# The small steps of two attention blocks, given two chains with a PSUM bank each and spread over the batch by a table of places

## The chip, the cores and the metric

One core of one Trainium2 chip runs the whole program in one launch. The time is that of one execution on the device, in microseconds (us). The kernel was timed three times; what counts is the median. Engines: PE is TensorE (PEld its weight loads), DVE is VectorE, ACT is ScalarE, POOL is GpSimd, and SP issues most of the DMAs.

## The reference

The input `x` is 8 sequences (the "batches" below) of 512 tokens with 128 channels. Four residual blocks follow each other:

```python
x = x + attn_a(layernorm(x))     # rotary positions, causal, 16 heads of 8 channels, softmax
x = x + ffn(layernorm(x))        # 8 experts (128 -> 512 -> 128, relu), the best 2 of 8 per token, weighted
x = x + attn_b(layernorm(x))     # hyperbolic: log map of the input, exp map of q and k, full softmax
x = x + ffn(layernorm(x))        # the same experts again

# attn_b, per head: the maps are scalings of a row by a function of its norm
h = log_map0(x)                  # arcsinh(n)/n * x
q, k, v = heads(h @ wq.T + bq), heads(h @ wk.T + bk), heads(h @ wv.T + bv)
q, k = exp_map0(q), exp_map0(k)  # sinh(n)/n * row
logits = -(q @ k.T - q_time * k_time.T) / sqrt(8)      # q_time = sqrt(1 + |q|^2)
out = softmax(logits) @ v @ wo.T + bo
```

All matrix products are to fp32 accuracy; the kernel writes q and k as three bfloat16 parts each, so that one bfloat16 matmul over stacked parts gives a score.

## The kernel before, in words

Attention a, experts, attention b, experts run one after the other. An attention runs over the 8 batches, and every batch is two *halves* of 8 heads each. In a half two streams of work are interleaved:

- **exps** ("e", 32 in a half): a score matmul with keys on the partitions (L1350 in `prob_unit`; in attention a a mask matmul follows, L1353), the exponential by ACT (L661), and after each four of them the weighted sum of the values on PE (L1366).
- **scores for the row maxima** ("s"): a score matmul with queries on the partitions (L1332, L1335 for the mask), and the row maximum by DVE (L1161). The maxima are those of the *next* half: an exp needs its row's maximum inside its operand. So when a half's last maximum is there, PE transposes all of them (L1324), DVE splits them into three bfloat16 parts (`maxparts`, L1169 to L1173), SP writes these by three DMAs into the rows of the operand (`max_rows`, L444), and only then may the next half's first exp matmul start.

PSUM has eight banks: three for the scores (s), three for the exps (e), one for the weighted sum (`outT`), and one, `misc`, for everything else.

Everything else are the *small steps*: what comes after a batch's exps (`POST`: transposes of the output oT0 to oT3, its projection, the second layernorm, the router's logits, the ranks of the tokens within their experts, and the scattering of the records by POOL), and what comes before a batch's scores (`PREP`: layernorm, projections, in a the rotation, in b the log map, the norms, square, root, sinh; then `PREP_END`, the transposes hypT0 to hypT3; then `split` into the three parts, by POOL, `write_parts` to DRAM and `stack` back into the operands, by SP). Each small step is a matmul or transpose into `misc`, a reading of it by ACT or DVE, and some DVE work; the next step's matmul waits until `misc` was read.

Nothing is scheduled at run time. `order` writes one list per half out by hand, and PE, ACT and DVE each walk that same list in order. Exps stand evenly over the half, scores over its first 60% (a) or 65% (b), and small steps evenly from 20% to 95 or 100%. `first_order` holds POST and the value projection (for the first half, with hypT0 to hypT3 of the next batch in its first 16%), `second_order` holds the ranks and the whole of PREP for the batch after the next. On DVE the small work is cut into `Pieces`; up to three pieces follow each maximum, and `reach` first issues all that is left of a step before it passes the next name:

```python
def reach(self, name):
    self.some(1000)
    if self.needs == name:
        self.needs = next(self.flow, "end")
```

SP's queue in a batch b: load the expert rows of batch b+2 (attention b), write the parts of b+1, stack them, the maximum rows of this batch's second half, and those of the next batch's first half. POOL's: split of b+1, second rstd of b-1, rows and rstd of b+2, the scatter of b-1, the sinh series of b+2. Before the first batch a *prologue* prepares batch 0 alone, splits it on DVE, and then runs a pass of scores without exps, in which batch 1 is prepared.

## Time and profile before

| | us |
|---|---|
| three runs | 1716.86, 1719.59, 1720.38 |
| median | 1719.59 |
| the profiled execution: its own time | 1718.08 |
| its span, first to last instruction | 1716.2 |

The profile is of one execution. A busy share says how long an engine had an instruction running; matmuls are pipelined, and their ends are modelled, so that PE's busy time is an upper figure for its work. The granted clock of PE is 1.00 at 2.4 GHz and 0.50 at 1.2 GHz; a stretch with a figure between has some of both. In the span, attention a takes about 0 to 582 us, the experts up to 739, attention b up to 1526, the experts again up to 1690, and the rest is the last sum and the output. An idle time is put down to the one who ended it.

### The profile page before, as it was taken

The numbers are of one execution on the slowest core, as the hardware profiler recorded it, in microseconds if no ns is written. First come the engines' busy times: TensorE is split into PE (matmuls) and PEld (weight loads), VectorE is DVE, ScalarE is ACT, GpSimd is POOL, SyncE is SP. The second block draws the span as 40 slices with busy tenths as digits, with TensorE's granted clock in tenths as the row PEclk, the third lists the DMA queues.
The fourth block names the chain that finished last, engine by engine and source line by source line (L and its number), as shares of the span: only waits on it lengthen the run. The fifth ranks groups of instructions, "written<-read, shape, count | busy, mean of one in ns | idle before, by whom it ended". The sixth has DMA issues, their size and how long they took to land.

```text
span 1716.2 us, 32285 instructions
## 1 busy us (share of the span) xinstructions
PE 1254.5 (73%) x8814; PEld 709.1 (41%) x8913; DVE 1112.9 (65%) x3236; ACT 782.1 (46%) x1814; POOL 503.9 (29%) x465
## 2 busy tenths in 40 slices
PE   2668888788887299923677768686868688719993
PEld 1334445444453299921212222232323132219993
DVE  4656766777673566634766858686868687256764
ACT  0145445454454044311456565656565565604431
POOL 3101321321312255431313141414233321224551
PEclk9989998998999599965799989898989899959996
DMA  3322202201200288702111111120202020017885
GB/s 116 116 81 77 73 32 78 88 30 64 88 14 14 89 238 242 209 27 96 41 58 48 51 53 59 46 65 31 79 14 97 14 85 14 14 57 219 244 249 159
DMA packets 114824, 148.83 MB, mean 87 GB/s; under 512 B 17255, under 2 KB 84079, under 8 KB 114524
## 3 DMA queue, kind: packets, MB, share of 16 engines
q1 hardware_dynamic: 85256, 82.75, 15.1%
q10 hardware_dynamic: 20736, 47.49, 10.3%
q0 software_dynamic: 8704, 17.06, 2.8%
q8 instruction: 59, 0.97, 0.3%
q14 instruction: 69, 0.57, 0.1%
HBM read 99.69 MB, written 48.07 MB: 86 GB/s over the span
## 4 chain that ended last, share of the span: by engine, by line
PE 50%; DVE 23%; issue 11%; ACT 5%; POOL 4%; DMA 3%; SPq 2%; another core or an unknown queue 1%; ACTq 1%; DVEq 1%; POOLq 0%
DVE negmax L1161 10%; PE ps L1366 9%; PE ps L1528 8%; PE ps L1541 8%; PE ps L1350 6%; PE ps L1332 5%; ACT shared L661 2%; PE ps L1388 2%; PE ps L1467 2%; DVE stats L836 1%; PE ps L1449 1%; PE ps L1335 1%; PE ps L1353 1%; PE ps L1454 1%
## 5 line engine op out<-in xcount | busy, mean ns | idle before, releaser
L661 ACT ACTIVATE shared<-ps 128x512 f32<-128x512 f32 (+3 forms) x1024 | 498.1, 520 | 445.2 <-PE ps L1353 226.8
L1161 DVE TENSOR_REDUCE negmax<-ps 128x1 f32<-128x512 f32 (+3 forms) x864 | 536.4, 662 | 157.2 <-PE ps L1335 69.2
L1332 PE MATMUL ps<-stacks 128*128 128x512 bf16 (+3 forms) x964 | 310.9, 359 | 111.8 <-DVE negmax L1161 64.4
L1350 PE MATMUL ps<-stacks 128*128 128x512 bf16 (+3 forms) x986 | 331.7, 362 | 56.0 <-ACT shared L661 46.6
L1366 PE MATMUL ps<-shared,vones 128*16 128x512 f32 (+3 forms) x2048 | 248.4, 559 | 17.5 <-ACT shared L661 11.0
L1332 PEld LDWEIGHTS ps<-stacks 128*128 128x128 bf16 x1024 | 99.7, 100 | 306.5 <-DVE negmax L1161 217.6
L528 POOL TENSOR_TENSOR rstd<-var_eps,neghalf 128x4 f32<-128x4 f32 x32 | 33.0, 1030 | 543.9 <-DVE var_eps L846 543.9
L632 POOL DMA_INDIRECT expert_rows<-shared,row_ids x144 | 141.2, 981 | 174.8 <-DVE shared L1274 139.5
L1350 PEld LDWEIGHTS ps<-stacks 128*128 128x128 bf16 x1024 | 102.5, 103 | 216.4 <-ACT shared L661 117.0
L575 POOL DMA_INDIRECT expert_lists<-rec_out,slots x128 | 127.5, 996 | 155.5 <-DVE rec_out L1126 118.8
L1528 PE MATMUL ps<-shared 128*128 128x128 f32 x1152 | 157.9, 282 | 13.9 <-ACT shared L771 13.9
L776 ACT ACTIVATE shared<-ps,shared 128x128 f32<-128x128 f32 x288 | 90.2, 364 | 163.6 <-PE ps L1528 147.8
L1541 PE MATMUL ps<-w,shared 128*128 x1152 | 153.5, 277 | 0.0
L1528 PEld LDWEIGHTS ps<-shared 128*128 128x128 f32 x1152 | 144.8, 197 | 15.7 <-ACT shared L771 15.7
L1541 PEld LDWEIGHTS ps<-w,shared 128*128 128x128 f32 x1152 | 141.4, 193 | 0.3
L1261 DVE TENSOR_SCALAR shared<-ps,shared 128x128 f32<-128x128 f32 x288 | 87.7, 346 | 64.8 <-PE ps L1528 63.4
L1353 PE MATMUL ps<-cbf 128*128 128x128 bf16 x512 | 111.3, 228 | 11.4 <-DMA stacks<-maxparts 8.5
L1335 PE MATMUL ps<-cbf 128*128 128x128 bf16 x512 | 101.7, 226 | 2.4 <-issue 0.7
L1366 PEld LDWEIGHTS ps<-shared,vones 128*16 128x16 f32 x2048 | 34.7, 96 | 96.2 <-issue 49.7
L1271 DVE TENSOR_TENSOR shared<-ps,shared 128x128 f32<-128x128 f32 x144 | 41.9, 291 | 47.5 <-PE ps L1541 46.3
L1520 PE MATMUL ps<-const,shared 128*128 128x128 f32 x144 | 40.2, 279 | 42.7 <-DMA shared<-expert_lists 21.7
L329 POOL TENSOR_TENSOR work<-work,parts 128x1024 f32<-128x1024 f32 (+1 forms) x14 | 43.4, 3102 | 83.9 <-ACT work L735 71.7
(190 smaller groups left out, 1450.6 us busy)
## 6 DMA issues: line engine op xcount, KB each, us to landing
shared<-in_wstream ACTq DMA_DIRECT2D x144, 322.0 KB
part_blocks<-parts SPq DMA_DIRECT2D x96, 144.0 KB
stacks<-part_blocks SPq DMA_DIRECT2D x64, 216.0 KB
part_blocks<-parts SPq DMA_DIRECT2D x96, 128.0 KB, 1.8
stacks<-part_blocks SPq DMA_DIRECT2D x64, 192.0 KB
shared<-expert_lists SPq DMA_DIRECT2D x144, 66.0 KB
hyp<-expert_rows SPq DMA_DIRECT2D x16, 256.0 KB, 3.4
shared<-expert_rows SPq DMA_DIRECT2D x16, 256.0 KB
```

What stands on the lines that cost most here:

```text
L575: nc.gpsimd.indirect_dma_start(list_dram[:, :], IndirectOffsetOnAxis(slots[:, k, t:t + 1], 0), rec_out[:, t, k, :], None).then_inc(s["scat ...
L632: nc.gpsimd.indirect_dma_start(y_dram[:, :], IndirectOffsetOnAxis(row_ids[:, k % 4:k % 4 + 1], 0), yrow[:, k % 4, :], None, bounds_check=T ...
L661: nc.scalar.activation(probs[:, quad % 4, h, 0:w], ps[:, BANKS + i % BANKS, 0:w], ACT.Exp, scale=SCALE).then_inc(s["exp_done"], 1)
L776: ins = nc.scalar.activation(hidT[:, k % 2, j, :], ps[:, 2 * (k % 2), j * P:(j + 1) * P], ACT.Relu, bias=wbuf[:, k, W_B1 + j:W_B1 + j + 1])
L1161: nc.vector.tensor_reduce(negmax[:, half, :].rearrange("p (g t q) -> p g t q", g=2, q=NT)[:, g, h0:h0 + nh, q], ps[:, i % BANKS, 0:nh * w] ...
L1332: mm = nc.tensor.matmul(ps[:, i % BANKS, o:o + w], qstacks[odd][:, first_tile(g) + h, q * P:(q + 1) * P], kstacks[odd][:, first_head(g) + ...
L1335: mm = nc.tensor.matmul(ps[:, i % BANKS, o + w - P:o + w], ident_bf, mask_s, start=False, stop=True)
L1350: mm = nc.tensor.matmul(st[:, 0:S - q0], kstacks[odd][:, first_head(g) + h, kt * P:(kt + 1) * P], qstacks[odd][:, first_tile(g) + h, q0:S] ...
L1353: mm = nc.tensor.matmul(st[:, 0:P], ident_bf, mask_t, start=False, stop=True)
L1366: mm = nc.tensor.matmul(outT[32 * h:32 * h + 16, q0:S], vones[:, kt, first_head(g) + h, :], probs[:, quad % 4, h, 0:S - q0], start=kt == 0 ...
L1528: mm = nc.tensor.matmul(ps[:, 2 * (k % 2) + j // 2, j % 2 * P:(j % 2 + 1) * P], wbuf[:, k, j * P:(j + 1) * P], xgT[:, k % 2, :], start=Tru ...
L1541: mm = nc.tensor.matmul(ps[:, 4 + k % 2, 0:P], hidT[:, k % 2, j, :], w2[:, ds(e * FF + j * P, P)], start=j == 0, stop=j == NF - 1)
```

## The change

- The table `PLACE` names for every small step a place between 0 and 2, where 1 is the middle of the batch. Steps of POST and of PREP now run in both halves, side by side. `batch_order` puts the steps of a half into the list; ACT and DVE have them a little later than PE (`LAG`), except for the steps that ACT begins.
- POST gets its own bank, `post_bank`; `misc` is left to PREP and the value projection. For this the exps lose one of three banks (`EBANKS` is 2).
- Exps and scores are spaced by their widths. The scores now end at 86% of a half (`SCORES_END`).
- DVE has four flows of pieces (POST with the ranks, PREP, the value bias, the layernorm), and after a maximum each gives one piece (in b POST gives two). `reach` does not issue what is left any more; an item "ahead" does that at the step's place, before the lag.
- Layernorm (`NORM`) is done three batches ahead, PREP with hypT0 to hypT3 and the split two batches ahead (before: PREP two ahead, hypT and split one ahead).
- SP's queue in a batch b: stack b+1, load rows of b+3, the maximum rows of this batch's second half, the first parts of b+2, the maximum rows of the next batch's first half, the other parts of b+2. The loaded expert rows get a buffer of their own.
- POOL's queue in a batch b: rows of b+3, sinh series of b+2, second rstd of b-1, rstd and roots of b+3, split of b+2, scatter of b-1.
- The prologue prepares batch 1 to its written parts, and the layernorm of batch 2.

```diff
-DVE_STEPS = {"a": (8, 42, 2), "b": (30, 43, 2)}
-PIECES = {"a": 3, "b": 3}
+DVE_STEPS = {"a": (0, 42, 2, 8), "b": (8, 43, 2, 22)}
+PIECES = {"a": (1, 1, 1, 1), "b": (2, 1, 1, 1)}
...
-BANKS = 3
+SBANKS, EBANKS = 3, 2
...
+NORM = {"a": ["rstd"], "b": ["rows", "rstd", "nc", "ln"]}
+PREP = {"a": ["normT", "proj0", "proj1", "proj2", "proj3"],
+        "b": ["normT", "proj0", "proj1", "square", "root", "sinh"]}
...
+SCORES_END = 0.86
+PLACE = {
+    "a": {"oT0": 0.20, "oT1": 0.31, "oT2": 0.42, "oT3": 0.53, "onormT": 0.66, "oproj": 0.78, "rstd2": 1.02,
+          "norm2T": 1.20, "rec": 1.22, "logits": 1.34, "rexp": 1.62, "rank": 1.76,
+          "vproj": 0.24, "normT": 0.38, "proj0": 0.60, "proj1": 0.88, "proj2": 1.12, "proj3": 1.28, "rstd": 1.50,
+          "vcopy1": 0.16, "vcopy0": 1.16},
+    "b": {"oT0": 0.20, "oT1": 0.31, "oT2": 0.42, "oT3": 0.53, "onormT": 0.66, "oproj": 0.78, "rstd2": 1.02,
+          "norm2T": 1.17, "rec": 1.19, "logits": 1.30, "rexp": 1.56, "rank": 1.70,
+          "vproj": 0.23, "normT": 0.33, "proj0": 0.42, "proj1": 0.52,
+          "square": 0.60, "root": 0.74, "sinh": 0.92, "hypT0": 1.12, "hypT1": 1.24, "hypT2": 1.36, "hypT3": 1.48,
+          "rows": 0.98, "rstd": 1.20, "nc": 1.40, "ln": 1.56,
+          "vcopy1": 0.16, "vcopy0": 1.16}}
+ACT_FIRST = ("rec", "rexp", "ln", "square", "root", "sinh", "vcopy0", "vcopy1")
+LAG = {"pe": 0.0, "act": 0.015, "dve": 0.03}
...
+def order(ph, eng, e, s, at, end=SCORES_END):
+    exps = [S + P - (kt * P if ph == "a" else 0) for _ in range(2) for kt in range(NT) for _ in range(4)]
+    maxima = [n * ((q + 1) * P if ph == "a" else S) + P for _, q, _, n in UNITS[ph]] + [S + P]
+    items = [(p, ("e", i)) for i, p in enumerate(spread(exps, 1.0) if e else [])]
+    items += [(p, ("s", i)) for i, p in enumerate(spread(maxima, end) if s else [])]
+    for p, name in at:
+        if eng == "dve":
+            items.append((p, ("ahead", name)))
+        lag = 0.0 if eng == "act" and name in ACT_FIRST else LAG[eng]
+        items.append((min(p + lag, 1.0), ("side", name)))
+    return [item for _, item in sorted(items, key=lambda it: it[0])]
...
+def prologue_order(ph, eng):
+    at = [(PLACE[ph][name] / 2, name) for name in PREP[ph] + PREP_END[ph] + NORM[ph] + ["vcopy0"]]
+    return order(ph, eng, False, True, at, 1.0)
...
         misc = ps[:, 7, :]
-        outT = ps[:, 6, :]
+        post_bank = ps[:, SBANKS + EBANKS + 1, :]
+        outT = ps[:, SBANKS + EBANKS, :]
...
-            def batch(ph, b, odd, prev, nxt, nxt2):
-                if nxt2 and ph == "b":
-                    load_rows(b + 2, False)
-                if nxt:
-                    write_parts(ph, b + 1, False)
-                if nxt:
+            def batch(ph, b, odd, prev, following):
+                if following >= 1:
                     for half in range(2):
                         stack(ph, b + 1, 1 - odd, half, not prev)
+                if following >= 3 and ph == "b":
+                    load_rows(b + 3, False)
                 max_rows(ph, b, odd, 1)
-                if nxt:
+                if following >= 2:
+                    write_parts(ph, b + 2, False, (0,))
+                if following >= 1:
                     max_rows(ph, b + 1, 1 - odd, 0)
+                if following >= 2:
+                    write_parts(ph, b + 2, False, (1, 2))
...
                 stack(ph, 0, 0, 1, True)
+                if ph == "b":
+                    load_rows(2, False)
+                write_parts(ph, 1, False)
                 max_rows(ph, 0, 0, 0)
...
                 def reach(self, name):
-                    self.some(1000)
                     if self.needs == name:
                         self.needs = next(self.flow, "end")
...
+                        for flow, n in zip(flows, PIECES[ph]):
+                            flow.some(n)
+                    owner = 0 if i in POST else 2 if i == "vproj" else 3 if i in NORM[ph] else 1
+                    if kind == "ahead":
+                        flows[owner].some(1000)
                     if kind == "side":
-                        side.reach(i)
+                        flows[owner].reach(i)
```

## Rows read from the trace of the kernel before

**Rows 1.** The page: busy us, share of the span and instructions of each engine

```profile
PE 1254.5 (73%) x8814; PEld 709.1 (41%) x8913; DVE 1112.9 (65%) x3236; ACT 782.1 (46%) x1814; POOL 503.9 (29%) x465
```

**Rows 2.** Busy time by stretch: length, PE, PEld, DVE, ACT, POOL, clock, DMA share, GB/s

```profile
125.35:432.61 307.26, 259.76 (x2268) 144.10 (x2298) 219.84 (x639) 155.14 (x390) 78.05 (x67) 0.93 0.19 62
310.40:341.79 31.39, 26.32 (x226) 14.62 (x229) 21.82 (x50) 14.71 (x37) 11.31 (x9) 1.00 0.32 108
341.79:371.40 29.61, 25.47 (x228) 14.00 (x232) 22.40 (x78) 16.24 (x41) 5.41 (x6) 0.88 0.05 18
954.03:1396.46 442.43, 333.40 (x1707) 119.10 (x1741) 322.62 (x871) 263.42 (x475) 144.05 (x129) 0.88 0.16 53
1042.69:1081.49 38.80, 30.90 (x165) 10.12 (x168) 32.79 (x105) 23.54 (x43) 8.95 (x9) 0.93 0.09 33
1081.49:1130.87 49.38, 35.55 (x178) 14.05 (x182) 31.70 (x70) 29.20 (x52) 20.08 (x18) 0.85 0.23 70
1396.46:1429.67 33.21, 28.57 (x161) 9.22 (x164) 27.65 (x76) 20.13 (x39) 4.00 (x4) 0.96 0.10 36
```

**Rows 3.** Groups by line, 954.03 to 1396.46: busy, mean ns | idle before, releasers

```profile
L1161 DVE TENSOR_REDUCE negmax<-ps 128x1 f32<-128x512 f32 x320 | 205.1, 679 | 36.2 <-PE ps L1332 26.9 <-remote 6.3 <-issue 1.9
L1350 PE MATMUL ps<-stacks 128*128 128x512 bf16 x307 | 120.0, 418 | 34.5 <-ACT shared L661 33.9 <-issue 0.3
L1332 PE MATMUL ps<-stacks 128*128 128x512 bf16 x300 | 111.4, 401 | 33.9 <-DVE negmax L1161 31.2 <-issue 1.4
L926 DVE TENSOR_REDUCE em<-hyp 128x128 f32<-128x1024 f32 x5 | 6.1, 1221 | 12.8 <-ACT hyp L714 12.8
L1324 PE MATMUL ps<-const,negmax 128*32 128x128 f32 x10 | 3.5, 351 | 11.1 <-DVE negmax L1161 11.1
```

**Rows 4.** Busy time of two short stretches of one batch of attention b

```profile
966.00:990.00 24.00, 19.08 (x103) 5.36 (x105) 22.20 (x64) 13.36 (x24) 5.71 (x5) 1.00 0.02 7
1088.00:1102.00 14.00, 5.98 (x30) 1.55 (x22) 5.55 (x13) 9.58 (x16) 4.96 (x10) 0.77 0.01 2
```

**Rows 5.** The second stretch in order of time: start, us, instruction [idle before it <-releaser]

```profile
1090.58 1.22 DVE L926 TENSOR_REDUCE em<-hyp 128x128 f32<-128x1024 f32 x1 [2.55 <-ACT hyp L714]
1091.54 1.28 ACT L718 ACT_TABLE_LOAD   x1
1097.28 0.61 PE L1350 MATMUL ps<-stacks 128*128 128x512 bf16 x1 [4.28 <-ACT shared L661]
1100.43 1.07 PE L1467 MATMUL ps<-const,hyp 128*72 128x128 f32 x4 [2.12 <-DVE hyp L960]
```

**Rows 6.** From a half's last maximum to the next half's first exp, attention a

```profile
69.16 0.28 PE L1324 MATMUL ps<-const,negmax 128*32 128x128 f32 x1 [1.36 <-DVE negmax L1161]
70.92 1.75 SPq L444 DMA_DIRECT2D stacks<-maxparts  x3
74.29 0.31 PE L1353 MATMUL ps<-cbf 128*128 128x128 bf16 x1 [3.21 <-DMA stacks<-maxparts]
```

**Rows 7.** PE in batch 0 of attention a, and in batch 0 of b

```profile
101.82 0.29 PE L1332 MATMUL ps<-stacks 128*128 128x128 bf16 x1 [5.01 <-DMA stacks<-part_blocks]
108.11 0.31 PE L1353 MATMUL ps<-cbf 128*128 128x128 bf16 x1 [5.25 <-DMA stacks<-maxparts]
879.33 0.61 PE L1350 MATMUL ps<-stacks 128*128 128x512 bf16 x1 [4.54 <-DMA stacks<-maxparts]
```

**Rows 8.** The prologue of attention b: first preparation, pass of scores, maximum rows, first split

```profile
757.57 1.15 PE L1444 MATMUL ps<-const,xn 128*128 128x128 f32 x4 [21.46 <-DVE xn L849]
785.91 2.08 PE L1433 MATMUL ps<-wb,xnT 128*128 128x128 f32 x8 [1.16 <-ACT work L735]
804.63 2.20 PE L1332 MATMUL ps<-stacks 128*128 128x512 bf16 x4 [16.64 <-issue]
837.80 1.75 SPq L444 DMA_DIRECT2D stacks<-maxparts  x3
849.85 4.08 POOL L329 TENSOR_TENSOR work<-work,parts 72x2048 f32<-72x2048 f32 x1 [14.86 <-ACT work L735]
```

More of the change, by code:

```diff
@@ L71 @@
          "b": [(g, q, h, 1) for g in range(2) for q in range(NT) for h in range(4)]}
-TIMES = {"a": (0.0, 0.6, 0.2, 0.95), "b": (0.0, 0.65, 0.2, 1.0)}
-ROOM = {"oproj": 2, "logits": 2, "rank": 2}
 QUADS = 2 * NT
 EXPS = 4 * QUADS
-BANKS = 3
-POST = ["oT0", "oT1", "oT2", "oT3", "onormT", "oproj", "rstd2", "norm2T", "rec", "logits", "rexp"]
-PREP = {"a": ["rstd", "normT", "proj0", "proj1", "proj2", "proj3"],
-        "b": ["rows", "rstd", "nc", "ln", "normT", "proj0", "proj1", "square", "root", "sinh"]}
@@ L83 @@
-PREP_END = {"a": [], "b": ["hypT0", "hypT1", "hypT2", "hypT3"]}
-def order(ph, e, s, early, side):
-    n = len(UNITS[ph]) + 1
-    start, end, side_start, side_end = TIMES[ph] if e else (0.0, 1.0, 0.0, 1.0)
-    items = [((i + 0.5) / EXPS, ("e", i)) for i in range(EXPS if e else 0)]
-    items += [(start + (end - start) * (i + 0.5) / n, ("s", i)) for i in range(n if s else 0)]
-    items += [(0.16 * (i + 1) / len(early), ("side", name)) for i, name in enumerate(early)]
-    room = [ROOM.get(name, 1) for name in side]
-    items += [(side_start + (side_end - side_start) * (sum(room[:i]) + 0.5) / sum(room), ("side", name))
-              for i, name in enumerate(side)]
-    return [item for _, item in sorted(items, key=lambda it: it[0])]
@@ new lines, in batch_order @@
+def batch_order(ph, eng, half, prev, following):
+    names = ["vcopy1"] + (POST if prev else []) + (["vproj", "vcopy0"] if following >= 1 else [])
+    names += (PREP[ph] + PREP_END[ph] if following >= 2 else []) + (NORM[ph] if following >= 3 else [])
+    at = [(PLACE[ph][name] - half, name) for name in names if half <= PLACE[ph][name] < half + 1]
+    return order(ph, eng, True, following >= 1 or not half, at)
+def prologue_order(ph, eng):
+    at = [(PLACE[ph][name] / 2, name) for name in PREP[ph] + PREP_END[ph] + NORM[ph] + ["vcopy0"]]
+    return order(ph, eng, False, True, at, 1.0)
@@ L545, in sinh_series @@
                 s = att["b"]
-                chain = rows_chain
+                chain = sinh_chain
+                chain.round(c)
                 pool.wait_ge(s["norm_in"], c + 1)
@@ L614, in attention @@
                         log_roots(c)
-                        sinh_series(c)
+                    if ph == "b" and not c:
+                        sinh_series(0)
+                split(pool, pool_chain[ph], ph, 1, False)
                 pool.wait_ge(first["emptied"], 2 * 16 if ph == "a" else 3 * 16)
@@ L746, in part, with batch @@
                         side(ph, i, b, start=not prev and i == "vcopy1")
-            def batch(ph, b, odd, prev, nxt, nxt2):
-                part(ph, b, 0, prev, first_order(ph, prev, nxt))
-                part(ph, b, 1, True, second_order(ph, prev, nxt, nxt2))
+            def batch(ph, b, odd, prev, following):
+                for half in range(2):
+                    part(ph, b, half, prev or half, batch_order(ph, "act", half, prev, following))
             def attention(ph):
-                for name in PREP[ph]:
+                for name in NORM[ph]:
+                    side(ph, name, -3)
+                for name in PREP[ph] + PREP_END[ph]:
+                    side(ph, name, -2, start=True)
+                for name in NORM[ph]:
                     side(ph, name, -2)
-                for name in PREP_END[ph]:
-                    side(ph, name, -1, start=True)
                 side(ph, "vproj", -1)
-                for kind, name in second_order(ph, False, True, True, e=False):
+                for kind, name in prologue_order(ph, "act"):
                     if kind == "side":
@@ L981, in prep @@
                     scale = lm[:, 11, :]
+                dve.wait_ge(s["normT_ready"], c)
                 for t in range(NT):
                     normalised(c, t, 0, xn, scale).then_inc(s["norm_ready"], 1)
+                chain.end()
+            def prep(ph, c):
+                s = att[ph]
+                chain = chains[ph][0]
+                chain.round(c)
                 if ph == "a":
@@ L1175, in maximum, with part @@
                 chain.end()
-            def part(ph, b, half, sequence, side):
+            def part(ph, b, half, sequence, flows):
                 for kind, i in sequence:
@@ L1199, in all_steps @@
                 for name in names:
+                    side.some(1000)
                     side.reach(name)
```

233 lines of the change are left out of this document (118 added, 115 removed).

## The prediction, written before the changed kernel ran

> **What bounds the kernel now.** I read the page's totals first: no engine is full [rows 1]; PE is busy 73% of the span, DVE 65%, ACT 46%. An average over stages says little, so next comes the table by stretch [rows 2], cut where PE transposes a half's maxima (L1324, two per batch [rows 3]). It shows two attentions with different limits. In a, five batches take 307.3 us, 61.5 each; PE is busy 52.0 of these, DVE 44.0, ACT 31.0. In b, five batches take 442.4 us, 88.5 each; PE 66.7, DVE 64.5, ACT 52.7. So about 9.5 us of a batch in a, and 22 to 24 us in b, have neither a busy PE nor a busy DVE to account for them, and the granted clock is below 1.00 in both (0.93, 0.88).
>
> Where these go in b is seen in the groups [rows 3] and in two short stretches [rows 4]. In the first, 966 to 990, DVE is busy 22.2 of 24.0 us (92.5%): PE waits for row maxima, 31.2 us over five batches. In the second, 1088 to 1102, PE is busy 6.0 of 14 us, DVE 5.6, the clock is 0.77. In order of time [rows 5] that is the end of PREP: DVE waits for ACT's square (2.55 us), ACT loads a table, the exps wait behind it (PE idle for 4.28 us until ACT freed a bank), then PE waits for DVE's hyp (2.12 us). Square, root and sinh need each other's results, and because lists are walked in order, maxima and exps of the other stream stand behind them. So a half of b is first bound by DVE, then by the latency of one chain. The half without PREP takes 33.2 us against 38.8 and 49.4 for the two with it [rows 2].
>
> In a the short waits are spread; the longest known ones are in batch 0, where PE waits 5.01 us for stacked operands and 5.25 us for maximum rows [rows 7].
>
> **The change part by part.** The sum is made against the profiled execution's 1718.1 us; the median, 1719.6, lies 1.5 above it.
>
> *Spreading the small steps over the batch, two flows beside each other, in b.* No instruction goes and none of weight is added: DVE keeps its 64.5 us per batch. What goes is the second stretch's idleness, because two small steps that depend on each other now stand some 0.1 of a half apart, with maxima between. What is late next is DVE itself. Its rate has two ends: 92.5% busy, as in the stretch where maxima were always there [rows 4], and 84.5%, as in the half 1042 to 1081 with maxima and pieces mixed (32.79 of 38.80) [rows 2]. I take 88%, between them: 64.5 / 0.88 = 73.3 us (ends 69.7 and 76.3).
>
> *Scores end at 86% of a half, not at 65%.* This adds a wait. From L1324 to the next half's first exp matmul is 74.29 - 69.16 = 5.1 us [rows 6]: transpose, DVE's parts, three issues by SP (1.75 us together), landing. Before, 35% of the exps hid it, 11 of 32. Now 14% do, 4 or 5 of 32, and behind PE's waiting exp stand all later scores, for which DVE waits. Per half the exposed part is between 0 (DVE has its own small steps then, sinh in the first half) and 5.1 us; I take half of it, 2.5, since 4 or 5 exps at some 0.5 us of ACT and PE are about 2.5 us (estimate: an L1350 takes 418 ns [rows 3], the weighted sum comes on top). So a batch of b comes to 73.3 + 2 x 2.5 = 78.3 us, ends 69.7 and 76.3 + 10.2 = 86.5. Five batches: 5 x (88.5 - 78.3) = **51 us gained** (ends 94 and 10).
>
> *The same in a.* Here PE is the fuller engine. The two halves of a batch show it at both clocks: 26.3 us busy at 1.00, 25.5 at 0.88 [rows 2]. A mean of 0.88 is 24% of the time at the lower level, so about 6 of the 25.5 us, worth half that at the higher: 22.4. PE's work is then 48.8 us per batch at the full clock. To it come the boundary (2 x 2.5) and what short waits remain. Now 9.5 us are idle; I keep 4, because oT, projections and rotation still wait for each other's reading, if less often with two banks. 48.8 + 5 + 4 = 57.8; ends 48.8 + 2 = 50.8 and 48.8 + 10.2 + 5 = 64.0, which is slower than now. Five batches: 5 x (61.5 - 57.8) = **18 us gained** (ends +53 and -13).
>
> *Two exp banks instead of three.* PE may be two exps ahead of ACT instead of three. Every ACT step longer than that run-ahead makes PE wait: square, and the table loads of root and ln (1.28 us each [rows 5]). At one exp per 1.2 us (78 / 64) a bank is worth 1.2 us; three such steps per batch of b are at most 3.6 us of PE, which DVE does not notice while the three score banks hold its next maxima. I take it as inside the 88%; uncovered it costs 5 x 3.6 = 18 us. In a ACT's side work is shorter than the distance between two exps; nothing.
>
> *SP's and POOL's queues.* Stacking now comes first in a batch, a batch after the parts were written; the parts' writing moves behind a batch's own maximum rows. In front of `max_rows` of the next batch stands now a wait for part 0 of batch b+2 (hypT3 at 1.48, maxima ready at 1.86), and that is early enough: hidden. The split's two subtracts are 4.08 us each on POOL [rows 8]; only the last writes and the next batch's stacks wait for them. If the order of arrival turned round, each half would wait for POOL; I give that no price of its own, it is in the boundary's upper end.
>
> *Batch 0.* The waits of [rows 7] go, since batch 1 is written in the prologue and stacked at once: 10.3 us in a, 4.5 in b. Batch 0 of b also no longer begins with the four hypT, which I put at 6 us (estimate: [rows 8] has 28.3 us from normT to the projection after hypT3, a third of it hypT, of which exps hid a third).
>
> *The prologue.* `write_parts` of batch 1 stands in front of the first `max_rows`. In b, normT to the end of hypT took 785.9 - 757.6 = 28.3 us with nothing between; it now starts some 5 us into the pass of scores (0.165 of 30); the split is at least 8.2 us, then writes. 5 + 28.3 + 8.2 + 3 = 44.5 us after 804.6, where before SP issued the maximum rows 33.2 us after it [rows 8]. Cost **11 us** (ends 0, if norm 1, which now lies under the stacking of batch 0 (16.6 us idle before L1332), pulls the chain forward, and 15). In a the chain is shorter; half, 6 us.
>
> *The last batches* have less to do than before (no PREP in the last two, hypT in neither); their halves were at 33 us already [rows 2]. With the half in front of 954 I take 5 us gained. The expert stages, the last batch's POST and the output don't change.
>
> Sum: 1718.1 - 51 - 18 - (10.3 + 4.5 + 6) + (11 + 6) - 5 = 1640; with 1.5 to the median, **1642 us**.
>
> Fewer banks could also touch the clock. In 966 to 990 it stays at 1.00 with PE busy 80% in short pieces; it is 0.77 where PE stood for 4.28 and 2.12 us [rows 4, 5]. The Trainium skill, TensorE: Matmul & The Clock Gate, "A second HAM failure mode: psum-queue depth-cycling", says that a PE which cycles through PSUM banks can idle briefly so often that its clock swings between its levels. By these rows the trace agrees for long waits and not for short ones; by that rule the time would be the fourth rival's.
>
> **The rivals.**
> 1. *Everything runs through.* DVE at 92.5% in b without any wait at the boundary (69.7), a at 51: 94 + 53 gained instead of 51 + 18, 1564 us. For it: 92.5% is shown. Against it: only for 24 us at a time, and 5.1 us between two halves have to be hidden under 4 or 5 exps. Halfway, 1600, is more believable.
> 2. *The boundary becomes the wait, and the kernel slower.* Place: PE's first exp of each half, behind `max_rows`. Taken with the engines' best (gain 147 without boundary), 32 halves with the full 5.1 us cost 163, so 1718 - 147 - 21 + 17 - 5 + 163 = 1725; with the short waits of a kept as they are (5.5 us in each of 5 batches more) 1752. It decides from about 4.9 us per half. Against it: DVE has small steps left at that point and the exps after 86% run at once.
> 3. *ACT and the two banks.* Uncovered 18 us in b, and the 84.5% for DVE (15 us): 1675. For it: 33.9 us of PE's idle time in five batches ends with ACT already [rows 3].
> 4. *The clock.* Many short stops of PE, one per exp with two banks, bring it to the lower level. At 0.88, 66.7 us of PE are 58.7 at the higher level and 117 at the lower [rows 2]. With half of this work done at the lower level (88) PE is b's bound at the old time; with three quarters a batch is 103 and the kernel 1718 + 5 x 14 = 1790. Against it: the 1.00 at 80% busy.
> 5. *It doesn't do what it says*: DVE's waits move to other names and the sum stays: 1718.
>
> **How the numbers follow.** Forecast (1615 to 1690) 0.53; rival 1 0.18; rival 3 0.13; rival 2 0.09; rival 4 0.03; no change 0.04. The time is the forecast's, 1642. The range leaves out half of rival 1 and what ends above 1705: 1588 to 1705. Faster by over 0.2% (3.4 us, about what a measurement of this kernel can tell from no change) is the forecast, rivals 1 and 3 and a little of 2: 0.85; within 0.2%: 0.04; slower: 0.11.
>
> **What would show each step.** Right: five batches of b near 78 us and DVE near 82% of them; no stretch of 14 us in which both PE and DVE are below half; clock of b above 0.93; PE idle until "DMA stacks<-maxparts" at the halves' starts, some 2.5 us each; L1332 in batch 0 of a without its wait for stacked operands; SP's first maximum rows of b later than 33 us after the pass begins. Wrong: the wait for maximum rows at 5 us in every half (rival 2), PE waiting for ACT over 50 us in five batches (rival 3), the clock at 0.8 or less (rival 4), or DVE's idle time at 24 us per batch under new names (rival 5).

## The result, and the profile after

The changed kernel takes 1666.71 us (median of 4 runs, 1664.72 to 1668.42) against 1719.48 us for the kernel before, run beside it: a ratio of 0.969 [0.968, 0.971], 53 us faster. The forecast was 77 us faster. The profiled execution took 1668.29 us, its span is 1666.3.

The page's totals first, the row that answers to [rows 1]:

```profile
PE 1229.4 (74%) x8800; PEld 699.5 (42%) x8913; DVE 1150.1 (69%) x3236; ACT 781.9 (47%) x1814; POOL 502.9 (30%) x465
```

The number to stop at is DVE's. It runs the same 3236 instructions as before, and it is busy 37.2 us longer. PE is busy 25.1 us less; ACT and POOL are within 1 us of what they were.

The table by stretch has the columns of [rows 2]. Its four rows are: four batches of a, four batches of b (each from one half's transpose of maxima, now L1380, to another), and then the first and the second half of one batch of b.

```profile
155.20:399.00 243.80, 206.42 (x1808) 112.96 (x1840) 183.34 (x504) 125.32 (x313) 64.52 (x56) 0.94 0.19 64
950.36:1278.00 327.64, 255.06 (x1367) 92.08 (x1393) 267.90 (x697) 207.62 (x380) 113.79 (x102) 0.92 0.18 57
1161.03:1197.23 36.20, 30.99 (x174) 12.51 (x178) 27.06 (x53) 24.92 (x43) 14.44 (x20) 1.00 0.34 105
1197.23:1241.30 44.07, 31.82 (x168) 10.37 (x172) 39.78 (x122) 26.92 (x52) 14.89 (x8) 0.89 0.07 21
```

A batch of b takes 81.9 us (88.5 before), a batch of a 61.0 (61.5). The second half of b is 8 us longer than the first, and DVE is busy 12.7 us longer in it.

Cut at the same marks, the span fell by 49.9 us like this: up to the first expert matmul (attention a) 592.8 to 580.0, 12.8 less; from there to the first exp of b (experts and b's prologue) 248.0 to 263.4, 15.4 more; first exp of b to the second experts 704.6 to 651.3, 53.3 less; the rest 0.8 more.

What PE waits for over the whole run (view of waits; us in total, times, longest):

```profile
PE ps L1388 <- DVE negmax L1208: 67.6, 43, 4.9
PE ps L1406 <- ACT shared L698: 61.4, 86, 2.7
PE ps L1406 <- DMA stacks<-maxparts: 23.3, 24, 2.8
PE ps L1380 <- DVE negmax L1208: 20.6, 26, 5.9
```

PE waits longer but more rarely for a free score bank (L1388): 43 times, 4.9 us at the longest, where it had been 91 times and 2.2 (64.4 us). The rows of maxima at the boundary cost about 1 us each. In the four batches of b, PE waits for a free score bank only four times, once per batch, but 18.2 us in total. These long waits are the ones to look up in order of time. The next rows are a stretch of the second half of b, sorted by start (start, us, instruction [idle before <-releaser]):

```profile
1223.29 4.06 POOL L358 TENSOR_TENSOR work<-work,parts 72x2048 f32<-72x2048 f32 x1 [6.98 <-DMA part_blocks<-parts]
1226.03 1.37 DVE L1129 TENSOR_TENSOR rt<-rt 128x32 f32<-128x32 f32 x1
1227.52 1.89 POOL L360 CAST parts<-work 72x2048 bf16<-72x2048 f32 x1 [0.17 <-POOL work L358]
1228.27 1.16 DVE L1136 TENSOR_TENSOR rk<-rk 128x4 f32<-128x4 f32 x1
1229.42 0.68 DVE L1208 TENSOR_REDUCE negmax<-ps 128x1 f32<-128x512 f32 x1
1229.49 4.06 POOL L362 TENSOR_TENSOR parts<-work,parts 72x2048 bf16<-72x2048 f32 x1
1230.02 3.55 DVE L1139 TENSOR_TENSOR rk<-rk 128x4 f32<-128x4 f32 x1
1235.67 0.61 PE L1388 MATMUL ps<-stacks 128*128 128x512 bf16 x1 [4.87 <-DVE negmax L1208]
```

L1139 adds two tiles of 4 numbers per partition. In the kernel before, the same instruction took 0.16 us; here it takes 3.55, and it ends at 1233.57, within 0.02 us of the end of POOL's L362 (1233.55). L1129 ends with L358, L1136 with the cast L360. The maximum L1208, which reads PSUM, takes its usual 0.68 us in between. So a VectorE operation with two inputs in SBUF stands until the GpSimd instruction in progress ends (called *the lock* below); POOL's own 4.06 us are what they were [rows 8]. The Trainium skill, "SBUF — State Buffer", section "Who interferes with whom", has this as a rule: the two engines share a pair of SBUF ports, and a VectorE instruction with two SBUF inputs contends with a GpSimd instruction that reads SBUF, the later one being blocked until the other ends. The trace agrees: the three operations end within 0.05 us of their GpSimd instruction. In the kernel before, the split fell where DVE had maxima and head outputs to do, all of them read from PSUM, and stretched nothing. The new order put it beside the routing's small operations.

The effect could have been seen in the trace before, beside another GpSimd instruction. Once per batch of b, POOL's addition of the expert rows holds up one of four scalings, so that the four take 2.11 us, where one alone takes 0.33:

```profile
1042.56 2.11 DVE L849 TENSOR_SCALAR rec_out<-x,moments,rstd 128x128 f32 x4
1042.81 1.27 POOL L541 TENSOR_TENSOR x<-x,hyp 128x512 f32 x1 [0.19 <-POOL x L539]
```

In a it is the same on a smaller scale. In the four batches, two of the routing's operations take 0.907 and 0.560 us on the mean where both took 0.192 before (the first: line, busy us, mean ns):

```profile
L1100 DVE TENSOR_TENSOR rt<-rt,rk 128x32 f32<-128x32 f32 x8 | 7.3, 907 | 0.1
```

### The profile page after: what moved, and what is told of

Same layout as the page of the kernel before. It is cut to its first block, busy times and chain, and to the rows that moved or that the text cites. A ratio compares the mean times of both kernels' runs of the same rounds, so it can differ in the third digit from the quotient of the medians.

```text
span 1666.3 us, 32299 instructions
## 1 busy us (share of the span) xinstructions
PE 1229.4 (74%) x8800; PEld 699.5 (42%) x8913; DVE 1150.1 (69%) x3236; ACT 781.9 (47%) x1814; POOL 502.9 (30%) x465
## 4 chain that ended last, share of the span: by engine, by line
PE 50%; DVE 20%; issue 11%; ACT 9%; DMA 4%; SPq 2%; ACTq 1%; POOL 1%; DVEq 0%; another core or an unknown queue 0%; POOLq 0%
PE ps L1583 8%; PE ps L1422 8%; PE ps L1596 8%; PE ps L1406 7%; PE ps L1388 6%; DVE negmax L1208 5%; ACT shared L698 4%; DMA stacks<-maxparts 2%; PE ps L1448 2%; PE ps L1509 2%; PE ps L1391 1%; SPq L473 1%; PE ps L1409 1%; DVE xn L889 1%; ACT oT L706 1%
## 5 line engine op out<-in xcount | busy, mean ns | idle before, releaser
L1208 DVE TENSOR_REDUCE negmax<-ps 128x1 f32<-128x512 f32 (+3 forms) x864 | 551.1, 662 | 208.7 <-PE ps L1391 113.8
L1388 PE MATMUL ps<-stacks 128*128 128x512 bf16 (+3 forms) x969 | 322.6, 360 | 108.2 <-DVE negmax L1208 67.6
L1406 PE MATMUL ps<-stacks 128*128 128x512 bf16 (+3 forms) x967 | 335.6, 359 | 90.2 <-ACT shared L698 61.4
L1422 PE MATMUL ps<-shared,vones 128*16 128x512 f32 (+3 forms) x2048 | 241.7, 545 | 5.1 <-ACT oT L706 1.6
L1388 PEld LDWEIGHTS ps<-stacks 128*128 128x128 bf16 x1024 | 103.0, 101 | 305.0 <-DVE negmax L1208 204.0
L1327 DVE TENSOR_TENSOR shared<-ps,shared 128x128 f32<-128x128 f32 x144 | 42.0, 291 | 49.9 <-PE ps L1596 49.9
L1575 PE MATMUL ps<-const,shared 128*128 128x128 f32 x144 | 40.5, 281 | 42.7 <-DMA shared<-expert_lists 21.7
L810 ACT COPY shared<-ps 128x128 f32<-128x128 f32 x144 | 38.4, 267 | 58.3 <-issue 56.0
L1422 PEld LDWEIGHTS ps<-shared,vones 128*16 128x16 f32 x2048 | 34.3, 95 | 72.3 <-issue 53.3
```

What stands on the lines that cost most here:

```text
L1208: nc.vector.tensor_reduce(negmax[:, half, :].rearrange("p (g t q) -> p g t q", g=2, q=NT)[:, g, h0:h0 + nh, q], ps[:, i % SBANKS, 0:nh * w ...
L1388: mm = nc.tensor.matmul(ps[:, i % SBANKS, o:o + w], qstacks[odd][:, first_tile(g) + h, q * P:(q + 1) * P], kstacks[odd][:, first_head(g) + ...
L1406: mm = nc.tensor.matmul(st[:, 0:S - q0], kstacks[odd][:, first_head(g) + h, kt * P:(kt + 1) * P], qstacks[odd][:, first_tile(g) + h, q0:S] ...
L1422: mm = nc.tensor.matmul(outT[32 * h:32 * h + 16, q0:S], vones[:, kt, first_head(g) + h, :], probs[:, quad % 4, h, 0:S - q0], start=kt == 0 ...
```

## Experiments

Theory 1: GpSimd's split holds VectorE up, and that is what the forecast missed. Theory 2: the table of places is lopsided, and b's second half is simply as long as DVE's work in it. Beside these stand the parts that the forecast did price: the second bank for small steps, the later end of the scores, two exp banks, the boundary.

### The split made tiny (b)

```
 src, n, w = hypT.rearrange("p c n -> p (c n)"), 72, 4 * S
+if not start:
+    w = 64
+    src = src[:, 0:w]
```

> Attention b only: GpSimd's split of operands from batch 1 on (two subtractions of 4.06 us and a cast of 1.89) is cut to 64 of 2048 columns; the other columns of the second and third part keep batch 0's values, so that part of the computation is left out. Theory 1 (a VectorE instruction with two SBUF inputs stands until GpSimd's subtraction ends): in each b batch the three stretched operations of the routing exponent (1.37, 1.16 and 3.55 us) fall to 0.15 to 0.19, VectorE's busy time over the whole run falls by 30 to 40 us, b's second halves go from 44 to 38 to 40 us, and the time falls by 30 to 50 us; attention a does not move. Theory 2 (the second half is long because its table of places is heavy): the operations shrink all the same, but the time falls by less than 10 us, because VectorE still has the second half's maxima and pieces to do and TensorE waits for those instead.

Measured: 1630.05 us (1627.30 to 1632.29), 0.948 [0.946, 0.950] of before, 36.7 us below the changed kernel. DVE is busy 1111.2 us, 38.9 less. Four batches of b, and in them the three operations (groups by line: busy, mean ns | idle before):

```profile
933.49:1242.49 309.00, 250.32 (x1367) 92.38 (x1394) 246.83 (x697) 207.35 (x380) 78.50 (x104) 0.94 0.20 61
```

```profile
L1132 DVE TENSOR_TENSOR rt<-rt 128x32 f32<-128x32 f32 x4 | 0.7, 182 | 0.0
L1139 DVE TENSOR_TENSOR rk<-rk 128x4 f32<-128x4 f32 x4 | 0.6, 162 | 0.1
L1142 DVE TENSOR_TENSOR rk<-rk 128x4 f32<-128x4 f32 x4 | 0.6, 152 | 0.0
```

Second halves fall from 44 to 45 us to 39 to 40; a batch of b takes 77.25 us. Attention a, the control, stays at 60.9. Theory 1 holds. Of the span's 40.5 us the four batches have 18.6; b's pass of scores has 10, its batch 0 has 7, its last batches 5. (PE's four long waits in these batches had 18.2.)

### The split in quarters

```
-chain.link(eng.tensor_tensor(src, src, parts[0:n, 0, 0:w], ALU.subtract))
+for lo, hi in cuts:                       # four cuts
+    ins = eng.tensor_tensor(src[:, lo:hi], src[:, lo:hi], parts[0:n, 0, lo:hi], ALU.subtract)
+chain.link(ins)
```

> Both attentions: each of GpSimd's two subtractions of the split is cut into 4 instructions of a quarter of the columns (4.06 us becomes 4 times about 1.0 to 1.1). Theory 1 (VectorE stands until the GpSimd instruction that is running ends): no VectorE operation stands longer than about 1.1 us, the longest (3.55) most of all; VectorE's busy time falls by 8 to 20 us and the time by 5 to 20. Rival (the quarters follow each other so closely that VectorE stands through all of them, or what counts is the bytes that both read): the stretched operations stay above 3 us, busy time stays within 3 us and the time within 4 us of the changed kernel, or above it for the extra instructions.

Measured: 1654.09 us (1652.76 to 1662.60), 0.963 [0.961, 0.966], 12.6 below the changed kernel. DVE's busy time fell by 7.7 us. In four batches of b:

```profile
L1140 DVE TENSOR_TENSOR rk<-rk 128x4 f32<-128x4 f32 x4 | 5.1, 1264 | 0.1
L1146 DVE TENSOR_SCALAR rk<-rk 128x4 f32<-128x4 f32 x4 | 4.4, 1089 | 0.1
L893 DVE TENSOR_SCALAR xn<-x,moments,lm 128x128 f32 x16 | 10.8, 730 | 0.1
```

In these batches no operation stands longer than 1.27 us. That one, L1140, stands beside the cast (1.89 us), which was not cut; beside the quarters (4.49 us for four) the longest is 1.19, about one quarter, so it is the single instruction that blocks. But DVE gets through sooner and meets the next quarters with other operations: `xn` goes from 0.341 to 0.730 us. In b little is won (81.2 us per batch); in a, 59.6 instead of 61.0. Shorter pieces limit the longest wait, not the sum.

### One bank for the small steps, three for exps

```
-SBANKS, EBANKS = 3, 2
+SBANKS, EBANKS = 3, 3
-post_bank = ps[:, SBANKS + EBANKS + 1, :]
+post_bank = misc
...
+for was_read in (misc_read, post_read):
+    if was_read:
+        pe.wait_ge(*was_read)
```

> One PSUM bank for the small steps of both chains again, in the order of the new table, and three banks for the exponents instead of two; five places of b are moved by 0.01 to 0.05 so that the steps alternate, and the scaling of a head's outputs follows its reciprocal at once. Theory A (the second bank is what lets the small steps run through): each small step now waits for the last one's read, TensorE's waits for VectorE and ScalarE grow, and the time goes to 1680 to 1710 us. Theory B (the even spread alone does it, the steps lie far enough apart for one bank, and the third exponent bank takes back the 18 us that the prediction gave to two): 1645 to 1668 us.

Measured: 1727.47 us (1724.34 to 1730.21), 1.005 [1.003, 1.007] of before, 60.8 above the changed kernel, more than theory A gave it. Waits of PE:

```profile
PE ps L1494 <- DVE onorm L1069: 11.3, 12, 1.1
PE ps L1475 <- DVE work L911: 6.1, 5, 1.2
PE ps L1408 <- ACT shared L698: 13.5, 40, 2.3
PE ps L1382 <- DVE negmax L1208: 37.7, 28, 3.1
PE ps L1390 <- DVE negmax L1208: 79.5, 59, 4.5
```

Steps of one chain (vproj, L1494; logits, L1475) now wait for the other chain's read of the bank, which does not happen with two banks. PE also waits 29 us more for maxima (L1382 and L1390, whose two waits are 88.2 us in the changed kernel). The third exp bank takes PE's waits for ACT from 61.4 to 13.5 us, and the kernel is slower all the same. Without the second bank, this spread table (with the five places moved) is worth less than nothing.

### The scores' end where it was

```
-SCORES_END = 0.86
+SCORES_END = {"a": 0.60, "b": 0.65}
```

> The maxima of a half end at 0.60 (a) and 0.65 (b) of it again, as before the change, instead of 0.86; all else as changed. Theory A (the later end lets VectorE keep pace, so TensorE waits less for a free score bank): undoing it costs 15 to 40 us, 1682 to 1707, with TensorE's waits for maxima up and its waits for the rows of maxima at the boundary (45.4 us in 40) nearly gone. Theory B (what the later end saves in pace it pays at the boundary): within 8 us of 1667.

Measured: 1717.13 us (1713.40 to 1723.01), 0.999 [0.997, 1.000], 50.4 above the changed kernel; the upper end of theory A is passed.

```profile
PE ps L1388 <- DVE negmax L1208: 76.9, 108, 4.5
PE ps L1380 <- DVE negmax L1208: 66.6, 32, 4.0
PE ps L1406 <- DMA stacks<-maxparts: 2.8, 1, 2.8
```

The boundary's waits are gone, as said (the 45.4 us in 40 count weight loads beside matmuls; the matmuls alone waited 27.8 us in 27 places), and the transpose of maxima, which stands in PE's queue ahead of exps, waits 46 us more for DVE. By the marks, 34 us of the loss are a's (67.1 instead of 61.0 us per batch); in b a batch is 81.7, as in the changed kernel. So in b the end seems to count for nothing; the last two runs show that it does, in the kernel with the places moved.

### Two score banks, three exp banks

```
-SBANKS, EBANKS = 3, 2
+SBANKS, EBANKS = 2, 3
```

> Two PSUM banks for the scores whose maxima are taken and three for the exponents, instead of three and two. Theory A (the third score bank is worth more than the third exponent bank: VectorE is the engine that falls behind, and TensorE's 61 us of waits for ScalarE at the exponents stand mostly in for other waits): waits for maxima grow by more than waits for ScalarE fall, 1675 to 1710 us. Theory B (two exponent banks are what now holds TensorE up, at the 18 us that the prediction put on them or more): 1640 to 1658 us.

Measured: 1680.92 us (1679.52 to 1683.17), 0.977 [0.975, 0.979], 14.2 above the changed kernel. Theory A.

```profile
PE ps L1388 <- DVE negmax L1208: 112.1, 127, 4.5
PE ps L1406 <- ACT shared L698: 10.6, 39, 0.5
PE ps L1406 <- DMA stacks<-maxparts: 38.8, 23, 3.6
```

PE's waits for ACT fall by 51 us, those for maxima rise by 45 and those for the rows of maxima by 15, and the kernel is slower: the total of one wait is no price, because others grow in its place. What a third exp bank would be worth beside three score banks and two for small steps was not tried: with the one for head outputs that makes nine, and `ps` has eight.

### The normalisation in the first half (b)

```
-"rows": 0.98, "rstd": 1.20, "nc": 1.40, "ln": 1.56,
+"rows": 0.30, "rstd": 0.42, "nc": 0.56, "ln": 0.70,
```

(with `load_rows` ahead of the stacks, and POOL's roots ahead of its series)

> Attention b only: the normalisation of batch b+3 (rows, rstd, nc, ln: some 7 us of VectorE per batch) moves from places 0.98 to 1.56 to 0.30 to 0.70, into the half in which VectorE has 27 us of work against 40 in the other; the rows of the experts are asked for ahead of the stacks, and GpSimd does this normalisation's roots ahead of the series. Theory 2 (the table is lopsided: the second half is as long as VectorE needs): the halves go from 36.5 and 44 to about 38 and 39, 2 to 4 us less per batch, and the time falls by 12 to 25 us. Theory 1 (GpSimd's subtraction is what lengthens the second half; the places matter little): the three stretched operations stay at 1.2 to 3.6 us, and the time falls by less than 8 us.

Measured: 1674.16 us (1672.06 to 1675.31), 0.973 [0.971, 0.975], 7.5 above the changed kernel. A second and a first half of b:

```profile
1121.88:1165.03 43.15, 31.56 (x172) 10.38 (x172) 36.74 (x93) 24.28 (x49) 11.26 (x5) 0.90 0.08 22
1165.03:1204.68 39.65, 32.66 (x174) 13.35 (x177) 30.26 (x82) 27.69 (x46) 17.79 (x22) 0.96 0.30 97
```

DVE has 3 us less in the second half, yet the half is only 1 us shorter; the first is 3 us longer. The operation that took 3.55 us takes 3.62. Theory 2 falls for the second half: its length came from where DVE stood still, not from how much it had. The first half has 3.2 us more of DVE's work and a lower clock (0.96 for 1.00); what lengthened it is not taken apart, and SP's and POOL's orders were changed in this run too.

### The split beside maxima alone (b)

```
-"rexp": 1.56, "rank": 1.70,   "hypT0": 1.12, ... "hypT3": 1.48,   "nc": 1.40, "ln": 1.56
+"rexp": 1.42, "rank": 1.90,   "hypT0": 1.18, ... "hypT3": 1.54,   "nc": 1.34, "ln": 1.46
```

> Attention b only, nothing left out: the routing exponent (1.56 to 1.42) and the end of the normalisation (1.40 and 1.56 to 1.34 and 1.46) come before the time of GpSimd's split, the ranks after it (1.70 to 1.90), and the transposes that release the split 0.06 later; so VectorE has maxima out of PSUM and little else while GpSimd subtracts. Theory 1: the stretched operations fall to about their plain 0.15 to 0.3 us and the time falls by 20 to 37 us, most of what leaving the split out gave (36.7). Rival (they are late by other waits, the split only moves onto the next ones, or the ranks now stand at the half's end and hold the next half up): less than 10 us.

Measured: 1642.15 us (1639.05 to 1644.18), 0.955 [0.953, 0.957], 24.6 below the changed kernel with every operation kept. A batch of b takes 77.7 us; it was 77.25 without the split. Eight numbers of the table give back what the lock took in the steady batches. It is not gone there: the cast of the maxima's second part (L1219, 0.21 us) now stands 1.1 to 2.3 us beside the split's last subtraction, at the ends of six second halves. The largest part of what is left is in the first pass of scores of b, in order of time:

```profile
824.07 4.10 POOL L358 TENSOR_TENSOR work<-work,parts 72x2048 f32<-72x2048 f32 x1 [2.09 <-ACT work L772]
824.77 3.42 DVE L957 TENSOR_TENSOR lm<-lm,rstd 128x4 f32<-128x4 f32 x1
828.22 6.56 DVE L889 TENSOR_SCALAR xn<-x,moments,lm 128x128 f32<-128x128 f32 x4
830.40 4.05 POOL L362 TENSOR_TENSOR parts<-work,parts 72x2048 bf16<-72x2048 f32 x1
835.44 1.20 PE L1388 MATMUL ps<-stacks 128*128 128x512 bf16 x2 [10.15 <-DVE negmax L1208]
```

### Both moves, the like in a, rows sent early

The table of a: `rstd` 0.50, `proj0` to `proj3` 0.60, 0.80, 1.00, 1.10, `norm2T` 1.18, `logits` 1.48, `rexp` 1.72, `rank` 1.86; b as in the last two edits together; and `max_rows` waits for each part by itself (diff below).

> Both moves together, and the like in a (its normalisation at 0.50 instead of 1.50; its projections at 0.60, 0.80, 1.00, 1.10; logits, exponent and ranks at 1.48, 1.72, 1.86, so that the split in a meets maxima alone), and each of the three rows of a maximum is sent as soon as it is written instead of all after the third. If the moves add up: 35 us (split alone) and 15 (normalisation) in b, 5 to 10 in a (the stretched operations there are 2.3 us per batch in VectorE's time) and 10 to 20 at the boundaries (45.4 us of waits in 40): 1590 to 1615 us. If they pay for the same idle time (TensorE's busy time and its clock become the bound): 1615 to 1640.

Measured: 1635.51 us (1634.99 to 1636.19), 0.951 [0.949, 0.952], 31.2 below the changed kernel, far from adding up. Four batches of a, then a second and a first half of b; then DVE's longest wait in that first half:

```profile
151.20:378.80 227.60, 199.89 (x1814) 110.67 (x1841) 167.35 (x500) 123.78 (x312) 63.66 (x55) 0.98 0.20 68
928.88:963.08 34.20, 28.64 (x159) 9.63 (x158) 29.19 (x81) 24.27 (x49) 7.66 (x4) 0.98 0.09 28
963.08:1013.80 50.72, 35.08 (x189) 14.77 (x192) 34.18 (x93) 27.78 (x46) 21.35 (x23) 0.87 0.24 76
```

```profile
DVE stats L879 <- POOL x L577: 7.7, 1, 7.7
```

Attention a gained: 56.9 us per batch. In b two moves collided: with the ranks at 1.90, POOL waits for the scatter of the entries until 985 before it adds the expert rows, and the normalisation, now at 0.30, stands in DVE's queue waiting for them. A second half of 34 us shows what b can do; the first pays it back.

### Places of a and b without the collision, and the pass

```
+PASS_PLACE = {"a": {}, "b": {"hypT0": 0.84, "hypT1": 0.89, "hypT2": 0.94, "hypT3": 0.98}}
...
-                write_parts(ph, 1, False)
                 max_rows(ph, 0, 0, 0)
+                write_parts(ph, 1, False)
```

(b's normalisation back at 0.98 to 1.46)

> Nothing left out. Attention b's places as in the run that moved the split alone (1642), attention a's as in the run with all moves (its four middle batches took 227.6 us there against 243.8 in the changed kernel, its last mark 24 us earlier), and in the first pass of scores of b the transposes that release GpSimd's split at 0.84 to 0.98 instead of 0.59 to 0.77, with the first maxima sent ahead of that split's parts. If a's gain and b's add: 1642 - 23 = 1619. Theory 1 for the pass: there the normalisation's last operations stood 3.42 and 6.56 us while GpSimd split, and TensorE waited 10.15 us for a maximum; with the split after the pass this goes and the pass is 6 to 12 us shorter, 1607 to 1614 in all. Rival: the split then meets batch 0's operations and the stacks of batch 1 come late, and the pass gives nothing: 1617 to 1625.

Measured: 1617.43 us (1613.39 to 1620.71), 0.940 [0.938, 0.943]. Four batches of a and of b:

```profile
156.30:384.70 228.40, 199.77 (x1816) 111.04 (x1841) 166.99 (x500) 123.89 (x312) 63.69 (x55) 0.98 0.20 68
919.50:1230.20 310.70, 250.57 (x1367) 92.45 (x1394) 254.89 (x697) 208.23 (x380) 113.84 (x103) 0.94 0.19 60
```

The pass, from the first score matmul to the transpose of maxima, takes 37.1 us instead of 45.8, and `xn` in it 1.12 us instead of 6.56: theory 1's 6 to 12 for the pass. But a gave 16 us up to its last mark, not 23: that mark is at 505.0 us in the run with the split moved alone, 481.8 in the one with all moves, 488.8 here and 486.1 in the next. Sending rows early has 2.7 of the missing 7; the rest is in batch 0, where a differs only in the order of the first maxima and batch 1's parts, which this edit turned round for a too: PE waits 5.3 us for the rows of batch 0's second half, and not at all there in the run with all moves.

### Each row of a maximum sent as soon as it is written

```
-sp.wait_ge(s["maxparts_ready"], 2 * c + half + 1)
 for j in range(3):
+    if j < 2:
+        sp.wait_ge(s["dve_max"], 2 * (2 * c + half) + j + 1)
+    else:
+        sp.wait_ge(s["maxparts_ready"], 2 * c + half + 1)
```

> As the run before it in this call, and each of the three rows of a maximum is sent as soon as it is written, instead of all three after the third. If the wait at the boundary of two halves (1.2 us each, TensorE for the rows of maxima) is that of the last row's transfer alone: nothing, within 4 us. If it is the queue's three issues one after the other (1.6 to 1.8 us for three): two of them are over when the third row is ready, 0.5 to 1 us at each of 30 boundaries, 10 to 25 us faster than the run without it.

Measured: 1602.36 us (1598.52 to 1605.39), 0.932 [0.930, 0.934] of before and 64.4 us below the changed kernel: the fastest here. PE's waits at the boundary:

```profile
PE ps L1411 <- DMA stacks<-maxparts: 15.6, 10, 2.7
PE ps L1414 <- DMA stacks<-maxparts: 8.6, 2, 5.5
```

Together these are 12 waits of 24.2 us; without the edit they were 24 of 36.5. The short ones, of up to 1.1 us, are gone, so it was the three issues. (The profiled executions of the two runs differ by 11.0 us, the medians by 15.) Most of what is left in b follows the lock: at the ends of six second halves the cast stands 1.0 to 2.8 us, and the six waits behind it have 10.0 of the 24.2 us. One of them:

```profile
1106.80 4.07 POOL L363 TENSOR_TENSOR parts<-work,parts 72x2048 bf16<-72x2048 f32 x1
1108.11 2.84 DVE L1224 CAST maxparts<-maxrest 32x128 bf16<-32x128 f32 x1
1113.42 0.39 PE L1411 MATMUL ps<-stacks 128*128 128x512 bf16 x1 [2.67 <-DMA stacks<-maxparts]
```

So even the fastest kernel here has this cost. A place for the split that avoids the cast, with all else kept, was not tried.

### b's scores ending at 0.76, and at 0.93

```
-SCORES_END = 0.86
+SCORES_END = {"a": 0.86, "b": 0.76}      # the other run: "b": 0.93
```

> As the run before it, with b's maxima ending at 0.76 of a half instead of 0.86 (a stays at 0.86). Putting both ends back cost 50 us, 34 of them in attention a's batches and under 1 us per batch in b's. Theory A (in b the end decides nothing between 0.65 and 0.86 but the boundary's wait): 3 to 12 us faster, the waits for the rows gone in b. Theory B (VectorE's pace counts in b too, now that nothing holds it up): 5 to 20 us slower.

> As the run with rows sent early (1602), with b's maxima ending at 0.93 of a half instead of 0.86. From 0.76 to 0.86 the time fell by 28.7 us. Theory A (the more evenly VectorE's maxima lie over the half, the less TensorE waits, and the boundary's wait stays small now that the rows go out early): 5 to 15 us faster. Theory B (0.07 of a half is some 2.7 us, less than VectorE's pieces, the issue and the landing of the rows take together, so every boundary in b waits 1 to 2 us longer): 5 to 25 us slower. Both together: within 5 us.

Measured: 1631.06 us (1623.37 to 1633.96) at 0.76 and 1624.05 (1622.56 to 1627.63) at 0.93, 28.7 and 21.7 above the 1602.36 at 0.86. Theory B both times. PE's waits, first at 0.76, then at 0.93:

```profile
PE ps L1393 <- DVE negmax L1213: 56.7, 80, 2.9
```

```profile
PE ps L1385 <- DVE negmax L1213: 40.9, 25, 3.7
```

At 0.86 these two are 28.5 and 15.0 us. At 0.76 maxima come too fast for DVE (and the cast of the maxima stands 3.5 to 3.8 us beside the split in five halves; how much that has of the loss is not separated). At 0.93 the transpose of maxima waits. The second is not the reason given: the rows' own waits did not grow (21.6 us), it is the last maximum that comes late. Seven waits of 2.8 to 3.7 us stand at the ends of *first* halves, where DVE has the residual sum, the second layernorm's statistics and sinh between the last maxima; in second halves, which have the ranks at 1.90, it is 0.8. One of the seven:

```profile
1081.16 1.06 DVE L881 BATCH_NORM_STATS2 stats<-x 128x6 f32 x4
1084.18 0.40 PE L1385 MATMUL ps<-const,negmax 128*32 128x128 f32 x1 [3.09 <-DVE negmax L1213]
```

Whether 0.93 would do with these steps elsewhere was not tried.

## Why the prediction was right, and where it was off

The direction, the order of the parts and the range were right (1588 to 1705); the gain was 53 us of the 77. By its own steps:

- **DVE "keeps its 64.5 us per batch" in b.** This is the step that failed. It is 267.90 / 4 = 67.0 us, and in the worst place. Five batches gained 5 x (88.5 - 81.9) = 33 us, not 51. The share came out as forecast (78.3 us meant 82% of DVE's 64.5; measured 81.8%), but by chance: the boundary took 0.9 us per half of these batches instead of 2.5, and outside it DVE was busy 67.0 of 80.2 us, 83.5%, just under the range's lower end of 84.5% and not the 88% taken. With the lock taken out the batch is 77.25 us, and with the split moved 77.7, against the forecast's 78.3; the whole kernel then takes 1630 or 1642. That the latter is the forecast's own number is chance, since a's gain and b's prologue missed by 9.5 and 4.4 us.
- **"The split's two subtracts ... only the last writes and the next batch's stacks wait for them."** The same failure from POOL's side. Its work was weighed by who waits for its result, not by whom it stops while it runs. Cutting it away in b gave 36.7 us, and keeping it but moving it 24.6, with 8.7 more in the pass.
- **Boundary, 2.5 us per half.** Oversized: about 1.0 us in each of 27 waits. Still worth 15 us when half the cause was taken away.
- **Attention a, 18 us for five batches.** A batch went from 61.5 to 61.0, not to 57.8. Attention a as a whole gained 12.8 us, where 22.3 were forecast with its batch 0 and prologue. DVE rose to 45.8 us per batch, by the same lock; with places that avoid it, a batch takes 57.1 and DVE 41.8 of it. The runs move a's places together, so how much the lock has in these 3.9 us and how much the spacing is not separated.
- **Batch 0.** PE's waits of [rows 7] are gone but for 0.8 and 0.7 us of the two for maximum rows. How much of a's 12.8 us they are can't be read off the marks, which lie at 0.86 of a half now and lay at 0.60 before.
- **Prologue of b, 11 us.** 15.4 measured, just over the upper end, and for another reason. SP's writes did not hold up the rows: their last issue was over at 836.6 us, and the transpose of maxima stood only at 838.9. The pass itself took 45.0 us instead of 30, because the second normalisation and the split ran side by side. Pulling them apart gave 8.7 back; the rest is not taken apart.
- **Two exp banks, inside the 88%.** Open in size. The swap shows that the third bank is worth more on the scores' side.
- **Rivals.** Everything runs through (1600): reached, but only with four more edits. The boundary: no. ACT and two banks: PE waits 61.4 us for ACT (34.9 in the four batches of b, where over 50 in five was the sign), and both runs that removed most of that gave up another bank for it and lost more. The clock: 0.92 in b, up from 0.88, just short of the 0.93 that was to show the forecast right. No change: no.

What the prediction treated as one bundle, the runs took apart: with the second bank gone, or the scores' end put back, the kernel is within 0.5% of the old time. Neither part alone makes the change.

## What to carry to other kernels

When GpSimd work is moved, list what VectorE does during it: here operations that read PSUM ran on, and so did reductions and reciprocals in SBUF; those with two operands in SBUF, and some with one, stood until the GpSimd instruction ended. It shows as an instruction count that stays while the engine's busy time grows, and as a tiny operation whose mean is far above its usual. And the total of one wait is no price: about 50 us of PE's waits for ACT went twice and the kernel got slower, because other waits grew, while 12 us at the boundary gave 15.

## What was not expected of the hardware

- A 128x4 multiplication on VectorE took 0.15 to 3.62 us, by what GpSimd was doing; GpSimd's subtraction took 4.05 to 4.15 us whatever VectorE did.
- GpSimd's cast (72x2048, 1.89 us) blocks as its subtractions do.
- Two inputs in SBUF are not needed. In all fourteen traces together, of the VectorE operations that began inside an instruction of the split, at least 0.4 us before its end, all 188 with two or more inputs in SBUF stood until that end. So did all 63 of `xn`, a scaling of one SBUF tile by two per-partition columns (0.34 us; 4.21 at the longest, in the pass of the run with the split moved alone), all 38 casts of one SBUF tile (`maxparts` from `maxrest`), and in the run with quarters, once per batch, a `TENSOR_SCALAR` of one tile and a constant (L1146, 1.09 us for 0.17). None of those with an input in PSUM did (the same cast out of PSUM: 0 of 34), and none of the 156 reductions and reciprocals of an SBUF tile (L1133, 0.15 us while the cast ran). What parts the forms with one SBUF input no run here tests.
- Three small DMA issues on one queue took 1.6 to 1.8 us; sending two of them ahead of the third was worth 15 us over 32 boundaries (11.0 between the two profiled executions).
